# Eighteen DRAM inputs of a fused perceiver block laid one behind another in one tensor

## The edit

Eighteen of the inputs are concatenated by the host into one DRAM tensor `in_blocks` for each core, in the order of their loads. The program declares that one tensor in place of eighteen, and a new helper cuts from it, for each name, a slice of the same shape as the input had. The SyncE program, the sizes, the order and the destinations of the loads stay as they are.

```diff
@@ -49,6 +49,9 @@
+ORDER = ["rows", "wq0", "wq1", "wk0", "wq2", "ctxT0", "wk1", "wq3", "ctxT1", "wk2", "ctxT2", "ctx0", "ctxT3", "ctx1",
+         "ctx2", "ctx3", "wv", "wo"]
@@ -80,6 +83,19 @@
+def blocks_of(flat, shapes):
+
+    views, at = {}, 0
+    for name, shape in shapes.items():
+        n = int(np.prod(shape))
+        view = flat[at:at + n].rearrange("(p n) -> p n", p=shape[0])
+        if len(shape) > 2:
+            view = view.rearrange("p (c n) -> p c n" if len(shape) == 3 else "p (c d n) -> p c d n",
+                                  **dict(zip("cd", shape[1:-1])))
+        views[name], at = view, at + n
+    return views
@@ -1214,11 +1230,15 @@
         own = {**every, **core_inputs(a, core)}
+        blocks = {n: own[n] for n in ORDER}
+        own = {n: v for n, v in own.items() if n not in blocks}
+        own["blocks"] = np.concatenate([v.reshape(-1) for v in blocks.values()])
         maps.append({f"in_{n}": _np.ascontiguousarray(v) for n, v in own.items()})
+    shapes = {n: v.shape for n, v in blocks.items()}
     nc = _bacc.Bacc("TRN2", target_bir_lowering=False, num_devices=1)
     ins = {n[3:]: nc.dram_tensor(n, v.shape, _mybir.dt.from_np(v.dtype), kind="ExternalInput").ap()
            for n, v in maps[0].items()}
     out = nc.dram_tensor("out_x", (P, D), F32, kind="ExternalOutput").ap()
-    perceiver_block(nc, ins, out)
+    perceiver_block(nc, {**ins, **blocks_of(ins["blocks"], shapes)}, out)
```

## What the kernel has to compute

```python
x = x + xattn(layernorm(x), ctx, ctx, Wq, bq, Wk, bk, Wv, bv, Wo, bo)   # 16 heads of 64, 257 keys
x = x + selective_scan_block(layernorm(x), W_x, W_dt, b_dt, A_log, D, W_out, b_out)  # 16 states
x = x + ffn(layernorm(x), k0, k1, k2, s0, s1, s2)    # weights +1/-1 from booleans, 512->1024->1024->256

def xattn(query, key, value, ...):
    q = query @ Wq + bq
    k = key @ Wk + bk
    v = value @ Wv + bv
    probs = softmax(einsum("bhqd,bhkd->bhqk", q, k) / 8)
    return einsum("bhqk,bhkd->bhqd", probs, v) @ Wo + bo
```

## Where the time went without the edit

| | before |
|---|---|
| median of 3 runs | 92.04 us (91.99 to 92.48) |
| profiled execution, its own time | 92.17 us |
| profiled execution, span of the slowest core (7) | 90.1 us |
| spans of the 8 cores | 89.5 to 90.1 us |
| PE (matmul) busy | 84.1 us, 93% of the span |
| DVE / ACT / POOL busy | 69% / 66% / 38% |
| data moved by DMA in the span | 11.19 MB, 124 GB/s on average |
| share of the load of `ctxT` in the chain that ended last | 8% |

### One profiled run, no edit

One profiled execution on the slowest core, in us unless ns is written; L12 is line 12 of the kernel. 1 busy time (PEld: TensorE's weight loads), 2 busy tenths in 40 slices (PEclk: granted clock), 3 DMA queues, 4 the chain that ended last, 5 costly groups with the idle time before them and its releaser, 6 DMA issues.

```text
span 90.1 us, 1790 instructions; the slowest of 8 cores (89.5 to 90.1 us)
## 1 busy us (share of the span) xinstructions
PE 84.1 (93%) x644; PEld 72.7 (81%) x644; DVE 62.1 (69%) x148; ACT 59.4 (66%) x142; POOL 34.7 (38%) x38
## 2 busy tenths in 40 slices
PE   4999999989999999999999999978999999999980
PEld 1359888879999999999987878644798988999970
DVE  0284476598989788797567365886998952885850
ACT  5020440789569598898999975679999813836530
POOL 5000486668541999400000018999995000000000
PEclk9999999999999999999999999999999999999998
DMA  1989999989999976789400000000000000000001
GB/s 39 202 213 292 283 301 299 346 309 371 270 277 342 300 147 37 151 221 317 153 22 0 0 0 0 7 0 0 0 0 0 0 0 0 0 7 0 0 4 58
DMA packets 4376, 11.19 MB, mean 124 GB/s; under 512 B 496, under 2 KB 1552, under 8 KB 3856
## 3 DMA queue, kind: packets, MB, share of 16 engines
q1 hardware_dynamic: 4368, 11.08, 43.8%
HBM read 10.95 MB, written 0.13 MB: 123 GB/s over the span
## 4 chain that ended last, share of the span: by engine, by line
PE 70%; DMA 8%; ACT 7%; DVE 5%; issue 2%; SPq 2%; POOL 2%; DVEq 0%; ACTq 0%
PE ps L406 24%; PE ps L691 9%; PE ps L627 8%; DMA ctxT_raw<-in_ctxT 8%; PE ps L636 4%; PE ps L539 4%; PE ps L494 3%; PE ps L398 3%; PE ps L399 3%; SPq L292 2%; PE ps L717 2%; ACT ps L750 2%; ACT w L774 1%; PE ps L498 1%; POOL ctxT_lo L315 1%
## 5 line engine op out<-in xcount | busy, mean ns | idle before, releaser
L742 ACT CAST qk_hi<-ps 128x512 fp32r<-128x512 f32 x8 | 4.3, 589 | 9.3 <-PE ps L453 9.3
L1005 DVE SCALAR_TENSOR_TENSOR zT<-last_probs,rows,ps 128x256 f32<-128x256 f32 x16 | 7.0, 476 | 3.8 <-PE ps L406 3.8
L750 ACT ACTIVATE ps<-ps,neg_max 128x257 f32<-128x257 f32 x16 | 7.4, 465 | 3.1 <-DVE neg_max L977 3.1
L627 PE MATMUL ps<-driven,tri_b 128*128 128x256 f32 x32 | 7.6, 384 | 0.5 <-DVE driven L1093 0.4
L360 POOL TENSOR_SCALAR w<-w_raw,sign 128x2048 fp32r<-128x2048 f32 x1 | 2.0, 1967 | 15.7 <-DVE w_raw L1023 15.7
L691 PE MATMUL ps<-h,w 128*128 128x256 f32 x64 | 7.9, 283 | 0.0
L691 PEld LDWEIGHTS ps<-h,w 128*128 128x128 f32 x64 | 7.7, 188 | 0.0
L627 PEld LDWEIGHTS ps<-driven,tri_b 128*128 128x128 f32 x32 | 5.8, 190 | 2.3 <-issue 1.7
L315 POOL TENSOR_TENSOR ctx_lo<-ctx_raw,ctx_hi 128x512 fp32r<-128x512 f32 x4 | 5.1, 1279 | 6.2 <-ACT ctx_hi L780 6.2
L406 PE MATMUL ps<-ctxT_hi,qk_hi 128*128 128x258 f32 x32 | 7.3, 308 | 0.2
L970 DVE TENSOR_TENSOR qk_lo<-ps,qk_hi 128x512 fp32r<-128x512 f32 x8 | 5.2, 684 | 2.9 <-ACT qk_hi L742 2.9
(11 more groups left out here) (154 smaller groups left out, 234.5 us busy)
## 6 DMA issues: line engine op xcount, KB each, us to landing
a_rows<-in_a_rows SPq DMA_DIRECT2D x1, 1536.0 KB, 15.8
ctxT_raw<-in_ctxT SPq DMA_DIRECT2D x4, 258.0 KB, 8.7
wq<-in_wq SPq DMA_DIRECT2D x4, 256.0 KB, 5.8
ctx_raw<-in_ctx SPq DMA_DIRECT2D x4, 256.0 KB, 9.6
wv<-in_wv SPq DMA_DIRECT2D x1, 1024.0 KB, 13.8
wo<-in_wo SPq DMA_DIRECT2D x1, 1024.0 KB, 15.9
k<-in_k SPq DMA_DIRECT2D x1, 1024.0 KB, 18.6
wkT<-in_wk SPq DMA_DIRECT2D x2, 256.0 KB, 6.3
```

What stands on the lines that cost most here:

```text
L627: last = pe.matmul(bank(NUM_BANK[half % len(NUM_BANK)], D, j * D), tri_b[:, c * NCH + n, :], driven[c][:, :, n, :], start=True, stop=True)
L750: last = act.activation(exps, exps, ACT.Exp, bias=neg_max[:, u % PB, gi:gi + 1], accum_out=row_sum[:, u % PB, gi:gi + 1])
L1005: last = dve.scalar_tensor_tensor(zT[:, c, half * H // 2:(half + 1) * H // 2, b * L:(b + 1) * L], last_probs[u % 2][:].rearrange("p (h q) ...
```

## Expected

The first context piece's load led the early chain, with TensorE the bound from about 9 us. Faster early reads of ctxT (0.4 us, partly usable) and rows (0.15 us) summed to 0 to 0.5 us, likeliest 0.1: 91.9 us, between 91.2 and 92.7.

## Timing with the edit

The kernel now needs 1.3% more time.

| | before | changed |
|---|---|---|
| median of 4 executions each | 92.26 us (91.99 to 93.6) | 93.3 us (92.9 to 93.81) |
| ratio of the times | | 1.013, 95% interval 1.0081 to 1.0179 |
| profiled execution, its own time | 92.17 us | 92.9 us |
| profiled execution, spans of the 8 cores | 89.5 to 90.1 us | 89.7 to 90.9 us |

A forecast was written before the change was run, and what follows sets the result against it.

The forecast's parts named there:

- the sum: Total over the loads at the start: 0 to 0.5 us of gain, likeliest 0.1 us, so 91.9 us.
- the rate of the reads: Early loads: the only thing that can differ; 213 GB/s at 4.5 to 6.75 us, which a better place could raise.
- slow case: Neighbouring blocks read together: early rate falls 10%, rows and first context piece 0.3 and 0.7 us later, 92.7 us.
- What it gains or loses moves everything behind it: Load of rows, 3.0 us, ahead of the first normalization: its change moves all that follows; 5% is 0.15 us.
- TensorE had other work there and could take up only a part of it: At 9 to 12 us, TensorE idle nil: only part of ctxT landing 0.4 us sooner could be used.
- 5% was taken of 8.7 us: Load of ctxT, median 8.7 us: if it gained 5%, it would land 0.4 us sooner.

The follow-up runs named there:

- the repetition: Changed kernel once more, unchanged, on the chip of the first group, the kernel before beside it: 92.40 to 92.67 us, ratio 1.0024 (0.996 to 1.0087).

## Afterwards

### Why the prediction was wrong

- **Predicted: 91.9 us, no change being likeliest, 92.7 us as the upper bound. Measured: 93.3 us against 92.26 us, ratio 1.013 (1.0081 to 1.0179).** The main cause of the measured outcome is that in each of the four executions of the changed kernel one to three of the eight cores were late (a span of 90.5 us or more), and the metric is the slowest of eight. The slowest cores took 90.9, 91.3, 91.2 and 91.8 us, while the mean over the cores was 90.15 us. In the profiled one, the only one of the four with a trace, the late core got its first loads late: the first context piece took 8.08 us from issue to landing instead of 7.14 us, the first score matmul began 0.95 us later, and the span was 0.8 us longer.

- **The step that failed: the sum, which took "the rate of the reads" for one number that the place of the data moves up or down.** From it came 0 to 0.5 us of gain, and a slow case of 92.7 us. The rate over all cores did not move: at 2 to 10 us it is 244 GB/s in the mean of 16 traced cores of the kernel before and 242 GB/s in that of 24 of the changed kernel. Single cores fell behind: 225 GB/s on the late core, where core 7 of the kernel before had 240. There the end of single loads was late. Of the sixteen increments that report the first context piece, thirteen had come by 6.46 us and the last three at 7.96 to 8.08 us. In all eleven of the 80 traced cores on which this piece took 7.4 us or more, half of its increments had come by 5.2 to 6.0 us, as on the others (5.59 us against 5.55 us in the mean). The sum had no term for such late ends, nor for the latest of eight cores. What makes them late is not shown.

- **The scatter between cores was there before the change.** The sum was made from one profile whose eight spans lay within 0.6 us (89.5 to 90.1). The kernel before, run again, had cores at the full granted clock from 88.9 to 91.7 us, and took 92.03 to 93.53 us when all its cores had it. One profile hid most of this. So a range up to 92.7 us was too narrow even for a change that does nothing.

- **The slow case was near the place, and missed in its reach and size.** It had a rate 10% lower, rows 0.3 us and the first context piece 0.7 us later. On the late core the rate was 6% lower (225 against 240 GB/s) and the piece 0.94 us later, but rows landed 0.7 us earlier (2.3 us instead of 3.0 us); in the mean of the traced cores the piece moved only from 6.56 to 6.73 us. "What it gains or loses moves everything behind it", said of rows, failed on this core: rows gained 0.7 us, and the span grew by 0.8 us.

- **"TensorE had other work there and could take up only a part of it" was said of a gain and holds on the profiled core of the kernel before**: TensorE's work ahead of the first scores ended at 12.16 us, and the context piece was ready, split into its two parts, at 12.22 us. Against a late piece this work is no cushion, since the order of its instructions is fixed: 0.94 us late gave 0.95 us at the scores and 0.8 us at the end. In another execution of the same program two cores differed by 1.64 us in the landing, 1.65 us at the scores and 1.6 us in the span. The slow case had also passed its 0.7 us on nearly whole; its size was what fell short. On the late core the context piece was not alone: TensorE waited 1.24 us for the second piece of Wk, and that product ended at 12.89 us, 0.62 us behind the 12.27 us at which the scores had started before; so most of the 0.95 us would have been lost with the context piece on time as well. A smaller slip: 5% was taken of 8.7 us, the median of four context pieces, where the first took 7.14 us.

- **Right: nothing changes in the issues, the descriptors and the bytes, and nothing behind the first stage.** Packets (4376), bytes (11.19 MB) and the 0.42 to 0.43 us of an early issue stayed. Over 46 traced cores the span less the start of the first transposes of probabilities was 70.7 to 71.4 us.

- **How much of the 1.3% is the change.** Timed again, the changed kernel had 92.40 to 92.67 us in four executions, and the kernel before 92.03 to 93.53 us in four; the ratio is 1.0024 (0.996 to 1.0087) without the two of the kernel before above 93 us, and 0.996 by the means with them. So 1.3% is hardly the size of the effect; four executions of a largest-of-eight scatter that much. Of all executions under 95 us, none left out, eleven of the kernel before have a mean of 92.64 us and eight of the changed kernel one of 92.95 us: 0.3 us, with a standard error of 0.26 us. Late cores are more frequent: 90.5 us or more in 16 of 97 cores at the full granted clock with the joined tensor and 10 of 167 with the tensors of the kernel before, a difference of 0.10 with an interval of 0.03 to 0.18; in the repetition alone they were 11 of 77 against 4 of 95. Drawing eight cores at random from all that were measured (the first four executions among them) gives a slowest of 90.85 us and 90.53 us in the mean, that is 0.3 us or 0.3%; their intervals, 90.63 to 91.04 and 90.29 to 90.75, overlap.

- **Whether and how the place in memory makes the late cores stays open.** Two theories were tried: misalignment (in the joined tensor all blocks but the first begin 1536 bytes off a multiple of 2048) and neighbourhood (transfers in flight together read one stretch of memory). With the loads alone, read 24 times from four layouts, the count that stands for the first context piece was reached after 5.71 us from separate tensors, 5.81 us from the joined one, 5.79 us from a joined one with its blocks filled up to 4096 bytes, and 5.78 us from separate tensors begun 1536 bytes in, each with an error of 0.08 us. So the first loads of no layout come faster or slower beyond the error; but with one semaphore for all loads that run could not see a late end of one of them. In the whole kernels the filled-up joined tensor had 7 late cores of 58, the separate misaligned one 15 of 77, separate ones declared in reverse order 4 of 35. By these counts the separate misaligned one stands apart from the kernel before (0.13 more, interval 0.05 to 0.22), which fits misalignment; by the landings of the first context piece (7.4 us or more in 8 of 24 cores of the joined kernel, in 1 of 16 of the misaligned) it does not. The two measures contradict each other, and neither misalignment nor neighbourhood is shown or excluded.

### What to carry to other kernels

Where a kernel runs on eight cores and the metric is the slowest, a change at the first loads acts on the latest arrival of eight, not on the mean; look at the spans of all cores over several executions before believing a per cent. A queue of instructions that is full has no slack against a late operand near its head; ask what stands behind it in order. A load can be late by its last few parts alone: look at the increments of its semaphore one by one, and give each load its own semaphore in a test of this. Laying inputs one behind another in memory gained nothing here, where each load was already one contiguous run with whole rows, and may cost 0.3%.

### What the runs showed that was not expected

A core can be late with its loads on time. On core 2 in a run of the joined and filled-up tensor (span 91.3 us, the longest of its full-clock cores) the first context piece was no later than on others, but TensorE ran its first projections slowly. The timeline of PE on it (start, duration, what):

```profile
6.15 0.80 PE L414 MATMUL ps<-xn1T,wq 128*128 128x128 f32 x2
6.74 0.63 PE L415 MATMUL ps<-xn1T,wq 128*128 128x128 f32 x2
7.17 0.63 PE L414 MATMUL ps<-xn1T,wq 128*128 128x128 f32 x2
7.59 0.64 PE L415 MATMUL ps<-xn1T,wq 128*128 128x128 f32 x2
8.02 0.63 PE L414 MATMUL ps<-xn1T,wq 128*128 128x128 f32 x2
...
9.87 1.27 PE L469 MATMUL ps<-qT,wkT 64*128 64x128 f32 x16
```

And that on core 7 of the kernel before, where the engine had done the same matmuls ahead of these, at times that agree within 0.01 us:

```profile
6.16 0.80 PE L398 MATMUL ps<-xn1T,wq 128*128 128x128 f32 x2
6.75 0.63 PE L399 MATMUL ps<-xn1T,wq 128*128 128x128 f32 x2
7.17 0.60 PE L398 MATMUL ps<-xn1T,wq 128*128 128x128 f32 x2
7.60 0.40 PE L399 MATMUL ps<-xn1T,wq 128*128 128x128 f32 x2
7.84 0.39 PE L398 MATMUL ps<-xn1T,wq 128*128 128x128 f32 x2
```

From 7.60 us a pair starts every 0.22 to 0.24 us instead of every 0.43 us on core 7 of the kernel before. On core 2 the pairs are still 0.43 us apart behind 8 us, and the products with Wk (L469) begin only at 9.87 us, where L453 of the kernel before began at 8.82 us. The granted clock of both stands at 1.00, the higher of the two levels, so this halving is not in that column. The window of core 2, with the columns of the earlier trace rows:

```profile
8.00:10.00 2.00, 2.00 (x12) 1.78 (x10) 0.45 (x2) 0.00 (x0) 0.61 (x1) 1.00 1.06 328
```

A separate misaligned run had the same on core 7 (91.7 us), where rows had landed after 3.4 us instead of 3.0 and TensorE had been idle for 0.46 us ahead of 4.30 us. "TensorE: Matmul & The Clock Gate" of the Trainium skill says under "What's actually happening" that the engine starts at half of its clock and that activity releases it; the spacing of 0.43 and 0.22 us agrees with two such levels. With it there are two ways for a core to be late, and only one of them goes through the first context piece: 2 of the 3 longest spans among the 46 traced cores are of this kind, and the core at 90.9 us of the changed kernel is of the other. None of the experiments was made to tell whether the layout bears on it.
